# A state-space scan's D*u term, silus and first block rearranged, and expert rows scattered straight onto the tokens

## The diff under test

In the scan the D*u matmuls move to states 9, 11 and 15 of the block (one group of channels each), and the sums start with state 0's matmul; the silu of z moves from state 9 to state 12; the first block's products, convolutions and step sizes go through all the PSUM banks that are idle then. The expert stages fill the DRAM buffer with `h` in place of zeros, so that the scatter adds onto the tokens; `add_rows` is gone: after the last scatter SyncE loads `h` back in four pieces, for which the next normalisation waits piece by piece, and after f3 the buffer is copied in DRAM straight to the output.

```diff
 def normalise(nc, R, tag):                      # stats(g) on VectorE
+                    if R.due:
+                        dve.wait_ge(R.back[g], R.due)
                     for t in range(4 * g, 4 * g + 4):
                         last = nc.vector.bn_stats(st[:, t], R.h[:, t])
...
 def expert_blocks(...):                         # SyncE, behind its weight loads
+                sp.wait_ge(s.sum, 1)
+                if out is None:
+                    for g in range(TILES // 4):
+                        sp.dma_start(R.h[:, 4 * g:4 * g + 4], dst[g * BLK:(g + 1) * BLK].rearrange("(t p) d -> p t d", p=P)).then_inc(R.back[g], 16)
+                    R.due += 16
+                else:
+                    sp.dma_start(out.rearrange("(p t) d -> p (t d)", p=P), dst[0:TOK].rearrange("(p t) d -> p (t d)", p=P)).then_inc(s.out, 16)
+                    sp.wait_ge(s.out, 16)
...
                 pool.wait_ge(sst[(NBLK - 1) % 2], 32 * ((NBLK - 1) // 2 + 1))
+                nc.gpsimd.sem_inc(s.sum, 1)
...
 def dispatch(...):                              # f0 and f3
-        zero = m.sb("zero", [P, TILES, D])
+        zero = m.sb("zero", [P, RT, D])
...
+                sp.dma_start(yd[0:TOK].rearrange("(t p) d -> p t d", p=P), R.h[:]).then_inc(s.x, 16)
                 sp.wait_ge(s.z, 1)
-                sp.dma_start(yd[0:TOK].rearrange("(t p) d -> p t d", p=P), zero[:]).then_inc(s.x, 16)
...
 def choose(...):                                # f1
-                sp.dma_start(yd.rearrange("(t p) d -> p t d", p=P), zero[:]).then_inc(s.x, 16)
...
+                sp.wait_ge(s.acc, TILES)
+                sp.dma_start(yd.rearrange("(t p) d -> p t d", p=P), R.h[:]).then_inc(s.x, 16)
...
 def mamba_scan(...):
+PE_D = (9, 11, 15)
+ACT_Z = 12
+        first_in = [py[0], py[1], py[2], xx[0], xx[1], bc[1]]
+        first_conv = [early, py[0], py[1]]
+        first_dt = [early, py[2], xx[0]]
...
                 for g in range(XZ):
-                    product_in(0, g)
+                    product_in(0, g, first_in[g])
                 for c in range(DC):
-                    convolve(0, c)
+                    convolve(0, c, first_conv[c], 1)
                 for c in range(DC):
-                    product_dt(0, c)
+                    product_dt(0, c, first_dt[c])
...
                 for i, b, last_block in each(pe):
-                    pe.wait_ge(s.out, i * DC + 1)
-                    for c in range(DC):
-                        nc.tensor.matmul(py[c][:], diag[:, c, 4], us[:, b, c], start=True, stop=False)
                     for n in range(NS):
                         if n + 1 < NS:
                             rows(i, n + 1, b)
...
+                        if n == 0:
+                            pe.wait_ge(s.out, i * DC + 1)
+                        if n in PE_D:
+                            c = PE_D.index(n)
+                            nc.tensor.matmul(py[c][:], diag[:, c, 4], us[:, b, c], start=False, stop=False)
                         for c in range(DC):
                             pe.wait_ge(s.hc, i * ST + (n * DC + c + 1) + RC * DC)
                             nc.tensor.matmul(py[c][:], R.ident[:], H[:, (n * DC + c) % RD],
-                                             start=False, stop=(n == NS - 1)).then_inc(s.yy, 1)
+                                             start=(n == 0), stop=(n == NS - 1)).then_inc(s.yy, 1)
...
                             if n == ACT_SILU:
-                                silus(i + 1, 1 - b)
+                                silu_u(i + 1, 1 - b)
+                            if n == ACT_Z:
+                                silu_z(i + 1)
```

More of the change, by code:

```diff
@@ L1095, in ffn0 @@
                       bias=I["f0_bi"], which=which)
-        add_rows(nc, R, "f0a", yd)
 def attention1(nc, R, I):
@@ L1331, in expert_blocks @@
 def expert_blocks(nc, R, tag, NBLK, F, up, down, act_fn, glu, src, ids, score, dst, bias=None, which=None,
-                  rounded=False):
+                  rounded=False, out=None):
     FC = F // P
@@ L1368, in expert_blocks @@
         with phase(nc, tag, "w0", "w1", "x0", "x1", "tr", "xt", "up", "gate", "hid", "down", "ev",
-                   "st0", "st1", "stored", "ro") as (block, s):
+                   "st0", "st1", "stored", "ro", "sum", "out") as (block, s):
             sx, sw, sst = (s.x0, s.x1), (s.w0, s.w1), (s.st0, s.st1)
@@ L1555, in _ @@
                 sp.dma_start(xd[0:TOK].rearrange("(t p) d -> p t d", p=P), R.xn[:]).then_inc(s.x, 16)
+                sp.dma_start(yd[0:TOK].rearrange("(t p) d -> p t d", p=P), R.h[:]).then_inc(s.x, 16)
                 sp.wait_ge(s.z, 1)
-                sp.dma_start(yd[0:TOK].rearrange("(t p) d -> p t d", p=P), zero[:]).then_inc(s.x, 16)
-                sp.dma_start(xd[TOK:TOK + ROWS].rearrange("(q p) d -> p q d", p=P), zero[:, 0:RT]).then_inc(s.x, 16)
-                sp.dma_start(yd[TOK:TOK + ROWS].rearrange("(q p) d -> p q d", p=P), zero[:, 0:RT]).then_inc(s.x, 16)
+                sp.dma_start(xd[TOK:TOK + ROWS].rearrange("(q p) d -> p q d", p=P), zero[:]).then_inc(s.x, 16)
+                sp.dma_start(yd[TOK:TOK + ROWS].rearrange("(q p) d -> p q d", p=P), zero[:]).then_inc(s.x, 16)
                 sp.wait_ge(s.x, 64)
@@ L1659, in _ @@
                 nc.vector.tensor_copy(score[:], po[:, C:2 * C])
[L1662 to L1674, removed]
 def ffn1(nc, R, I):
@@ L1688, in ffn1 @@
         expert_blocks(nc, R, "f1e", E, 768, I["f1_up"], I["f1_down"], ACT.Silu, True, xd, ids, score, yd)
-        add_rows(nc, R, "f1a", yd)
 def choose(nc, R, I, ids, score, xd, yd):
@@ L1733, in choose @@
         oh = r.sb("oh", [P, 2, TILES, CAP], BF16)
-        zero = r.sb("zero", [P, TILES, D])
         FS = 384 // P
@@ L1748, in choose @@
         pg = r.ps("pg", [P, 512])
-        with phase(nc, "f1r", "w", "c", "g", "lg", "sg", "sd", "x", "cnt", "tot", "v", "n", "tt", "z", "oh",
+        with phase(nc, "f1r", "w", "c", "g", "lg", "sg", "sd", "x", "cnt", "tot", "v", "n", "tt", "oh",
                    "rh", "id", "io", "tk", "ws", "up", "upr", "hid", "dn", "dnr", "acc") as (block, s):
@@ L1763, in _ @@
                 sp.dma_start(xd.rearrange("(t p) d -> p t d", p=P), R.xn[:]).then_inc(s.x, 16)
-                sp.wait_ge(s.z, 1)
-                sp.dma_start(yd.rearrange("(t p) d -> p t d", p=P), zero[:]).then_inc(s.x, 16)
                 sp.dma_start(tok[:], I["f1_tok"]).then_inc(s.tk, 16)
                 sp.dma_start(io[:], I["f1_io"]).then_inc(s.tk, 16)
+                sp.wait_ge(s.acc, TILES)
+                sp.dma_start(yd.rearrange("(t p) d -> p t d", p=P), R.h[:]).then_inc(s.x, 16)
                 sp.wait_ge(s.x, 32)
@@ L1773, in _ @@
                 nc.gpsimd.memset(thr[:], 0).then_inc(s.io, 1)
-                nc.gpsimd.memset(zero[:], 0.0).then_inc(s.z, 1)
                 for n in range(CHUNKS):
@@ L2295, in _, with product_in, convolve @@
                 nc.tensor.sem_inc(s.yy, RD)
-                def product_in(j, g):
-                    pe.wait_ge(s.free, j * USES + (g + 1))
+                def product_in(j, g, bank=early):
+                    if bank is early:
+                        pe.wait_ge(s.free, j * USES + (g + 1))
                     for c in range(KC):
-                        last = nc.tensor.matmul(early[:], win[:, c, g * P:(g + 1) * P], at(xp, j)[:, c],
+                        last = nc.tensor.matmul(bank[:], win[:, c, g * P:(g + 1) * P], at(xp, j)[:, c],
                                                 start=(c == 0), stop=(c == KC - 1))
                     last.then_inc(s.full, 1)
-                def convolve(j, c):
-                    pe.wait_ge(s.free, j * USES + (CONV + c + 1))
+                def convolve(j, c, bank=early, after=CONV):
+                    pe.wait_ge(s.free, j * USES + (after + c + 1))
                     for k in range(4):
-                        last = nc.tensor.matmul(seqs(early[:]), diag[:, c, k], xc[:, c, :, k:k + SEQ],
+                        last = nc.tensor.matmul(seqs(bank[:]), diag[:, c, k], xc[:, c, :, k:k + SEQ],
                                                 start=(k == 0), stop=(k == 3))
@@ L2319, in product_x, with product_dt @@
                     last.then_inc(s.full, 1)
-                def product_dt(j, c):
-                    pe.wait_ge(s.free, j * USES + (DTS + c + 1))
-                    nc.tensor.matmul(early[:], dw[dtr, c * P:(c + 1) * P], rest[dtr, :], start=True, stop=True).then_inc(s.full, 1)
+                def product_dt(j, c, bank=early):
+                    if bank is early:
+                        pe.wait_ge(s.free, j * USES + (DTS + c + 1))
+                    nc.tensor.matmul(bank[:], dw[dtr, c * P:(c + 1) * P], rest[dtr, :], start=True, stop=True).then_inc(s.full, 1)
                 def rows(i, n, b):
@@ L2374, in _, with store_in, store_conv, silu_u @@
                     nc.scalar.sem_inc(sem, 1)
-                def store_in(j, g):
+                def store_in(j, g, bank=early):
```

(33 more changed lines are left out.)

## What the kernel has to compute

```python
def mamba(x, ...):                              # once forward, once on the reversed tokens
    xc, z = split(x @ in_w.T, 2, axis=-1)
    u = silu(conv_b + sum(conv_w[:, k] * xpad[:, k:k + L, :] for k in range(4)))
    dtx, Bm, Cm = split(u @ xproj_w.T, ...)
    dt = softplus(dtx @ dt_w.T + dt_b)
    h = exp(dt * A) * h + dt * Bm * u           # 16 states for each channel, along the sequence
    y = sum(h * C over the states) + u * Dp     # the D*u term
    return (y * silu(z)) @ out_w.T

h = h + experts0(layernorm(h))    # f0: 8 experts, 2 for each token
h = h + experts1(layernorm(h))    # f1: 16 experts of 256 chosen tokens, and a shared expert
h = h + mamba_block(layernorm(h)) # a3
h = h + experts3(layernorm(h))    # f3: 8 experts, 1 for each token; the last step
```

## The kernel as it stood

| | |
|---|---|
| median of 3 runs | 3379.44 us (3373.45 to 3382.59) |
| profiled execution | 3387.39 us, span 3385.5 us |
| TensorE (matmul) busy | 2708.0 us, 80% |
| VectorE busy | 1770.4 us, 52% |
| ScalarE busy | 1054.8 us, 31% |
| GpSimd busy | 1199.0 us, 35% |
| scan's VectorE scans (L2490, two groups) | 297.3 + 152.9 us |
| `add_rows` (L1674), three times | one add of 3.36 us each |
| VectorE idle ahead of those adds, for the load | 19.7 us (f0), 20.0 us (f1), 19.8 us (f3) |

### Its profile

How to read it: one execution, slowest core, us unless ns; L and a number is a source line. 1 busy time by engine, 2 the same in 40 slices (tenths; PEclk the granted TensorE clock), 3 DMA queues, 4 the chain that set the end, 5 groups by cost and what they waited for, 6 DMA issues and landing times. The chain is left out here.

```text
span 3385.5 us, 63652 instructions
## 1 busy us (share of the span) xinstructions
PE 2708.0 (80%) x24406; PEld 1886.5 (56%) x24406; DVE 1770.4 (52%) x3358; ACT 1054.8 (31%) x1765; POOL 1199.0 (35%) x986
## 2 busy tenths in 40 slices
PE   5776699597689699777799979678888778866596
PEld 5465699445655599644699958323333223313595
DVE  6353200275523722127677721329889889896222
ACT  2332144202411021122233322135454555543121
POOL 3011255260202033200266610006656556663153
PEclk9866799797775599886799988869999999998698
DMA  5000466300010155400000030001111111110364
GB/s 138 12 2 6 120 165 166 83 0 3 10 56 0 49 128 149 101 10 2 2 5 4 5 94 1 17 18 46 41 42 42 38 40 47 41 44 12 97 163 117
DMA packets 91338, 179.37 MB, mean 53 GB/s; under 512 B 15366, under 2 KB 55323, under 8 KB 87675
## 3 DMA queue, kind: packets, MB, share of 16 engines
q1 hardware_dynamic: 69610, 154.18, 16.6%
q0 software_dynamic: 21504, 22.03, 3.5%
HBM read 152.83 MB, written 23.35 MB: 52 GB/s over the span
## 5 line engine op out<-in xcount | busy, mean ns | idle before, releaser
L2290 POOL TENSOR_TENSOR ms_H<-ms_H,ms_Cs 128x512 f32<-128x512 f32 x384 | 487.9, 1299 | 379.9 <-DVE ms_H L2490 379.9
L2362 PE MATMUL ms_y<-ms_H,ident 128*128 128x512 f32 x768 | 407.2, 644 | 101.7 <-POOL ms_H L2290 91.8
L2427 ACT ACTIVATE ms_dA<-ms_dt,ms_A 128x504 f32<-128x504 f32 x384 | 266.1, 710 | 220.2 <-DVE ms_H L2490 216.6
L2362 PEld LDWEIGHTS ms_y<-ms_H,ident 128*128 128x128 f32 x768 | 135.7, 196 | 353.7 <-POOL ms_H L2290 281.4
L2490 DVE TENSOR_TENSOR_SCAN ms_H<-ms_dA,ms_x 128x512 f32<-128x512 f32 x256 | 297.3, 1203 | 16.0 <-ACT ms_dA L2427 15.8
L1189 POOL TENSOR_TENSOR nw_T<-nw_N,nw_i 128x384 f32<-128x384 f32 x192 | 188.8, 1016 | 99.9 <-DVE nw_N L1303 93.4
L2484 DVE TENSOR_TENSOR ms_x<-ms_w,ms_du 128x512 f32<-128x512 f32 x256 | 163.8, 686 | 49.7 <-PE ms_w L2328 47.9
L1436 PE MATMUL f1e_u<-f1e_xT,f1e_wu 96*128 96x256 f32 x768 | 170.8, 383 | 0.9 <-ACT f1e_xT L1462 0.9
L1436 PEld LDWEIGHTS f1e_u<-f1e_xT,f1e_wu 96*128 96x128 f32 x768 | 147.0, 192 | 21.0 <-issue 1.3
L2490 DVE TENSOR_TENSOR_SCAN ms_H<-ms_dA,ms_w 128x512 f32<-128x512 f32 x128 | 152.9, 1195 | 0.0
L1262 ACT ACTIVATE nw_Q<-nw_p 128x384 f32<-128x384 f32 x192 | 94.3, 491 | 187.3 <-PE nw_p L1208 187.3
(11 more groups left out here) (489 smaller groups left out, 5133.8 us busy)
## 6 DMA issues: line engine op xcount, KB each, us to landing
ms_Cs<-ms_C SPq DMA_DIRECT2D x128, 256.0 KB, 3.3
f1e_wu<-in_f_up SPq DMA_DIRECT2D x16, 1152.0 KB, 7.5
f0e_wu<-in_f_up SPq DMA_DIRECT2D x24, 576.0 KB, 4.0
f0e_wd<-in_f_down SPq DMA_DIRECT2D x24, 576.0 KB, 5.5
f3e_wu<-in_f_up SPq DMA_DIRECT2D x16, 768.0 KB, 5.6
f1e_wd<-in_f_down SPq DMA_DIRECT2D x16, 576.0 KB, 8.6
tok_xt<-in_x SPq DMA_DIRECT2D x16, 480.0 KB, 4.2
f3e_wd<-in_f_down SPq DMA_DIRECT2D x16, 384.0 KB, 6.0
```

Of the source, the lines that this page charges most:

```text
L2290: nc.gpsimd.tensor_tensor(H[:, q % RD], H[:, q % RD], Cs[:, n % RC], ALU.mult).then_inc(s.hc, 1)
L2362: nc.tensor.matmul(py[c][:], R.ident[:], H[:, (n * DC + c) % RD], start=False, stop=(n == NS - 1)).then_inc(s.yy, 1)
L2427: nc.scalar.activation(seqs(dA[:, q % RA])[:, :, 1:], seqs(dts[:, b, c])[:, :, 1:], ACT.Exp, scale=A[:, c, n:n + 1]).then_inc(s.ea, 1)
```

## Measured

Run time went down by 3.3%.

The kernel after takes 3272.82 us (median of 4 runs, 3261.45 to 3279.01), the kernel before 3381.02 us beside it: 108 us less, a ratio of 0.9673 (95% interval 0.9652 to 0.9693). The profiled execution has a span of 3274.3 us against 3385.5.

| stretch | before | after | difference |
|---|---|---|---|
| start to f0's last scatter | 622.9 | 621.7 | -1.2 |
| to the next normalisation's first instruction | 21.1 | 9.3 | -11.8 |
| to f1's last scatter (nearly all of it as before) | 778.5 | 770.1 | -8.4 |
| to the next normalisation's first instruction | 21.4 | 9.7 | -11.7 |
| to the scan's first input product (not changed) | 759.2 | 763.2 | +4.0 |

What follows compares the result with a forecast made beforehand. The prediction took VectorE as the scan's clock, with the final load, add and store setting the end. Savings of 38 + 10 + 13 + 13 + 20 = 94 us gave 3285 us, 8 in 10 between 3262 and 3312.

Steps and rivals of the forecast that it cites:

- The boundary of two blocks: Scan, where 512-column blocks meet: VectorE's 5.41 us wait for state 1's broadcast row goes, about 5.5 us at 7 boundaries, 38 us.
- the change lets the row go first: Block boundary: state 1's row is issued ahead of the three D*u matmuls, about 5.5 us at each of 7 boundaries.
- The silus apart: Scan's tenth state: separating the two silus hides 1.5 of VectorE's 2.24 us wait for ScalarE's exponentials, 10 us in 7 blocks.
- The first block: Scan's first block, prepared through one bank: six banks should give back 13 us of queueing by products, convolutions and the rest.
- 24 matmuls of 0.59 us: First block's input products: their matmuls need 14.2 us, against 26.9 us from first product to first convolution.
- The ends of the expert stages: After the last scatters: one copy replaces load, add and store at the end, 13 us; two other stages overlap loads, 10 each.
- The rival: Scan and tail: moved matmuls and silu switches add waits over 8 us a block, slow copy; 3392 us; slower given 0.02.

## Afterwards

### Why the prediction came out right, and where its sizes were off

The forecast was 3285 us, 94 us less, from five terms; the kernel took 3272.82, 108 us less, inside the range of 3262 to 3312. The main cause is that VectorE, which sets the scan's pace, waits less there: 46.4 us less, of them 36.7 for the broadcast rows of B, as TensorE now broadcasts state 1's row first and does D\*u inside the block, and 9.7 for ScalarE's exponentials, as the two silus stand apart. The ends of the expert stages are 40.4 us shorter, and the first block of the scan is ready 21.1 us sooner. Undoing three of these parts one at a time cost 40.6 us with the old ends of the expert stages put back alone, 32.3 with D\*u back at the block boundary, and 25.0 with the first block through one bank; the exponentials' 9.7 us are read from the trace, as no run undid them. Together that is 107.6 us. By the intervals of the ratios each of the three differences is known to about 9 us, so that close a sum is partly luck.

- **The boundary of two blocks, forecast 38 us: the size was right, the reason half of it.** VectorE's waits for the rows of B fell from 47.9 to 11.2 us, and putting D\*u back cost 32.3 us. But the step "the change lets the row go first" gave the whole to the order. With the row first and D\*u still at the boundary the kernel took 3293.35 us and waited 27.8 us, so the order is worth about half. The other half is TensorE's time for D\*u, 4.60 us right after an idle stretch, which then made state 2's row late. In the middle of a block the same matmuls run at the full clock, 592 ns each, and cause no new wait: none of VectorE's waits for a row is longer than 1.0 us, and the one for state 10's is 1.00 us where it was 0.99.
- **The silus apart, forecast 10 us: right.** The wait for the exponentials of state 10 (numbered from 0), which follow the silus, is 0.86 us where it was 2.24, and the total 6.1 us where it was 15.8; it stayed at 6.1 with D\*u put back.
- **The first block, forecast 13 us: the step that failed.** It measured 21.1 us in the traces and 25.0 when one bank was put back alone. The forecast set "24 matmuls of 0.59 us" against 26.9 us and took the difference, 12.7 us, for queueing. That 0.59 us is the median over the whole scan; in the first block four matmuls took 3.78 us, 0.95 each, at a granted clock of 0.50, and the longest in the same row, 1222 ns, hinted at it. Through one bank TensorE was busy for 22.7 of 27.0 us, in groups of 3.78 us with gaps of 0.69, and stayed at 1.2 GHz all along: of that stretch 4.3 us were waiting and not 12.7. The clock rose with the first convolution, 5.75 us unbroken. With all banks it worked without a break and had the full clock from its second product on (0.98 from 2177.80 to 2186.50). Filling the gaps of the single bank with useless matmuls made the block ready 10.7 us sooner (8.4 us in the medians), so the clock was about half of the gain. That the products alone then took 12.5 us, 14.4 less, near the forecast's 12.7, is luck; the other 6.7 us came from the convolutions and what follows them, of which the forecast said that they queue likewise, but for which its sum held nothing. The Trainium skill, "TensorE: Matmul & The Clock Gate", Part 1 (the HAM clock gate), says that "the default state is throttled, and activity releases the throttle"; the granted clocks here, 0.50 with gaps and 0.90 with the gaps filled, agree.
- **The ends of the expert stages, forecast 13 + 10 + 10 us: too small.** They measured 16.9, 11.8 and 11.7 us. Behind f0 and f1 the load was hidden: the next normalisation was held by the phase's barrier and not by the first pieces. At f3 the forecast counted VectorE's idle 19.80 us from the last scatter's issue, but they began 2.7 us ahead of it, at 3354.60. It left 15.2 of the 28.2 us from that issue to the end, and 11.3 remained. The load used to be issued 9.7 us after the last scatter, in a phase of its own; the copy goes out 3.6 us after it, in the experts' phase. The 11.4 us from the load's issue to the store's are gone, and the copy takes 7.8 us to the end where the store took 7.1.
- **The rival (3392 us, for which the forecast gives no sum): D\*u and the silus making new waits of over 8 us a block, and a slow copy at the end.** Neither came. In the scan no kind of VectorE's waits grew by more than 1.1 us in sum, and the copy landed 6.9 us after its issue.
- **What no term held:** 8.4 us less from f0 to f1 and 4.0 more up to the scan in the profiled execution. With the same instructions the time from f0's last scatter to f1's was 799.6 and 791.7 us in two executions, so these are not put down to the change.

### What to carry to other kernels

Where TensorE waits for one PSUM bank, look at the granted clock of that stretch before pricing the queue: here it stood at half speed through gaps of 0.69 us. More banks took away both the queue and the low clock, and filler work the low clock alone. Work that needs a hand-over between engines is best taken out of the moment of the hand-over and put where its engine is already running, with what the next engine waits for issued first; issuing that first alone gave about half here, and the move without it was not run. And a scatter that adds in DRAM can add onto the residual itself: the add goes, the load hides behind the end of the phase, and after the last stage there is nothing to load.

### What the runs showed of the hardware that was not expected

With the first block through one bank TensorE stayed at 1.2 GHz for 26.9 us while it was busy for 22.7 of them, with gaps of only 0.69 us; six additional matmul pairs in those gaps made the stretch 17.9 us. Later in the same block it kept the full clock (1.00 from 2236.50 to 2244.80 in the kernel before) through gaps of 0.78 us, in convolutions of 3.70 us. Where two blocks meet, TensorE stands idle for 5.8 to 7.8 us, and the six matmuls behind that take 4.6 to 5.0 us, against 2.74 when they follow other work. The first two rows are of the kernel before, the third of the kernel after:

```profile
2236.53 3.70 PE L2309 MATMUL ms_early<-ms_xc,ms_diag 128*128 128x512 f32 x8 [0.78 <-ACT ms_u L2383]
...
2373.16 5.01 PE L2344 MATMUL ms_y<-ms_u,ms_diag 128*128 128x512 f32 x6 [7.75 <-DVE m_yg L2498]
```

```profile
2321.39 4.62 PE L2367 MATMUL ms_y<-ms_H,ident 128*128 128x512 f32 x6 [5.88 <-DVE m_yg L2508]
```

That loss is still there in the kernel after, but now it falls on state 0's sums, and VectorE takes up state 2 behind them without a wait.
